# Earlier fills, split and earlier stack loads, and a fifth tile's tasks in the attention stage

### Which function is being tuned?

```python
x = x + xattn(layernorm(x), ctx)     # 16 heads of 16: softmax(q k^T / 4) v, then Wo, bo
x = x + ffn(layernorm(x))

def ffn(x):                          # 8 heads, 64 keys each way, 16 of 4096 experts a head
    x_norm = x * rsqrt(mean(x * x) + eps) * norm_w
    q   = (x_norm @ wq).reshape(B, T, 8, 2, 128)
    sim = einsum('bthpd,hkpd->pbthk', q, keys)
    s1, i1 = top_k(sim[0], 16);  s2, i2 = top_k(sim[1], 16)
    final_scores, pk = top_k(s1[..., :, None] + s2[..., None, :], 16)   # over 256 pairs
    final_idx = (i1 * 64 + i2) at pk
    hidden = gelu(einsum('btd,bthkd->bthk', x_norm, expert_down[final_idx])) * relu(final_scores)
    return einsum('bthk,bthkd->btd', hidden, expert_up[final_idx])
```

### What does the change do?

The ones in the key stacks are filled as pairs of bf16 in one fp32 word and before the first norm's root; the values get only their upper 16 columns filled, after the norm is applied. ScalarE issues the six loads of group 0's key stack, after its fourth projection. SyncE loads the stacks of groups 1 to 3 ahead of or within slots 0 and 1. The fifth tile's first 15 tasks are in slots 16 and 17, its last two in steps 1 and 2 of pass -1; its weights, transpose and store follow at steps 3 and 6 in place of 9 and 13.

```diff
+TWO_ONES = float(np.uint32(0x3F803F80).view(np.float32))
-        for _n in range(FH):
-            choice.setdefault((choice_start(LAST) + (4 + 7 * _n // 2) // 16, (4 + 7 * _n // 2) % 16), []).append((LAST, *TASKS[_n]))
+        for _n in range(len(TASKS) - 2):
+            choice.setdefault((choice_start(LAST) + (4 + 9 * _n // 5) // 16, (4 + 9 * _n // 5) % 16), []).append((LAST, *TASKS[_n]))
-               (4, "yT", (B - 1, 0)), (5, "yT", (B - 1, 1)), (13, "tok", LAST)]
+               (4, "yT", (B - 1, 0)), (5, "yT", (B - 1, 1)), (6, "tok", LAST)]
+        def stack(g, w, s):
+            b, r = g // HG, g % HG
+            tile, n, c = (qst, 0, QPART[s]) if w == "q" else (kst, 1, KPART[s])
+            rows = parts_d[b, n, c, r * HG * DK:(r + 1) * HG * DK, :]
+            return tile[g % 4][s * DK:(s + 1) * DK], rows.rearrange("(h d) t -> d h t", d=DK)
...
-            def load_stacks(g):
+            def load_stacks(g, which=("q", "k")):
                 b, r = g // HG, g % HG
-                for n in (2 * (r // 2), 2 * (r // 2) + 1):
-                    sp.wait_ge(part_wr[n], 16 * (b + 1))
                 if g >= 4:
                     sp.wait_ge(pv_done, 4 * (g - 3))
-                for w, (dst, pick) in enumerate(((qst, QPART), (kst, KPART))):
-                    for s, c in enumerate(pick):
-                        src = parts_d[b, w, c, r * HG * DK:(r + 1) * HG * DK, :].rearrange("(h d) t -> d h t", d=DK)
-                        sp.dma_start(dst[g % 4][s * DK:(s + 1) * DK], src).then_inc(st_ld[g % 4], 16)
+                for w in which:
+                    sp.wait_ge(part_wr[2 * (r // 2) + (w == "k")], 16 * (b + 1))
+                    for s in range(NSLOT):
+                        dst, src = stack(g, w, s)
+                        sp.dma_start(dst, src).then_inc(st_ld[g % 4], 16)
...
             store_parts(0, 1)
-            load_stacks(0)
+            load_stacks(0, ("q",))
             store_parts(0, 2)
             store_parts(0, 3)
+            load_stacks(1)
             for g in range(SLOTS):
                 b, r = g // HG, g % HG
                 if 1 <= g <= NG:
                     relay_max(g - 1)
-                if g + 1 < NG:
+                if g < 2:
+                    load_stacks(g + 2)
+                elif 3 <= g < NG - 1:
                     load_stacks(g + 1)
...
-                if q == 13:
+                if q == 6:
                     store_choice(LAST)
...
+            def set_ones(i):
+                pool.wait_ge(consts, 5 + i)
+                two = kst[i][SK:SK + MR].rearrange("p h t -> p (h t)").bitcast(F32)
+                nc.gpsimd.memset(two, TWO_ONES).then_inc(consts, 1)
+            for i in range(4):
+                set_ones(i)
+            pool.wait_ge(consts, 9)
             first_rstd(0)
-            pool.wait_ge(ln_rstd, 2)
-            for i in range(4):
-                pool.wait_ge(consts, 5 + i)
-                nc.gpsimd.memset(kst[i][SK:SK + MR], 1.0).then_inc(consts, 1)
-            pool.wait_ge(consts, 9)
+            pool.wait_ge(ln_out, 4)
             for i in range(2):
-                nc.gpsimd.memset(v_sb[i], 1.0).then_inc(consts, 1)
+                nc.gpsimd.memset(v_sb[i][:, :, :, DK:32], 1.0).then_inc(consts, 1)
...
-                if q == 9:
+                if q == 3:
                     weight_parts(LAST)
...
             for _, name, index in before:
                 take(name, index)
+                if (name, index) == ("proj", (0, 3)):
+                    act.wait_ge(part_wr[1], 16)
+                    for s in range(NSLOT):
+                        dst, src = stack(0, "k", s)
+                        nc.scalar.dma_start(dst, src).then_inc(st_ld[0], 16)
...
-                if 1 <= q <= len(TASKS) - FH:
-                    choose_experts(LAST, *TASKS[FH + q - 1])
+                if q in (1, 2):
+                    choose_experts(LAST, *TASKS[len(TASKS) - 3 + q])
```

### What does the profiler show before the change?

How to read it: one execution, slowest core, us unless ns; L and a number is a source line. 1 busy time by engine, 2 the same in 40 slices (tenths; PEclk the granted TensorE clock), 3 DMA queues, 4 the chain that set the end, 5 groups by cost and what they waited for, 6 DMA issues and landing times.

```text
span 1186.7 us, 28163 instructions
## 1 busy us (share of the span) xinstructions
PE 1032.1 (87%) x10088; PEld 721.1 (61%) x10088; DVE 951.8 (80%) x4847; ACT 393.8 (33%) x725; POOL 640.9 (54%) x793
## 2 busy tenths in 40 slices
PE   4779989877878676479989989999999999999998
PEld 2434434323313223367878878888888878888887
DVE  4756566989998977999999899999989999953210
ACT  2246655443544353232222222222222222222211
POOL 6340340343021215567777877878777786787511
PEclk9789999888978888679999999999999999999999
DMA  5344324131221102610000000000010000010000
GB/s 169 118 146 124 116 81 127 56 112 47 90 75 43 49 7 105 246 32 6 22 21 21 22 11 26 27 11 27 7 34 22 21 16 16 26 34 8 2 18 10
DMA packets 60347, 63.82 MB, mean 54 GB/s; under 512 B 7184, under 2 KB 56592, under 8 KB 59696
## 3 DMA queue, kind: packets, MB, share of 16 engines
q1 hardware_dynamic: 60208, 62.03, 16.6%
HBM read 42.34 MB, written 19.66 MB: 52 GB/s over the span
## 4 chain that ended last, share of the span: by engine, by line
DVE 38%; PE 36%; POOL 12%; issue 7%; DMA 2%; ACT 2%; SPq 2%; DVEq 0%; POOLq 0%; ACTq 0%
PE bank L1363 33%; POOL mem L848 5%; DVE mem L1318 5%; DVE mem L1273 4%; DVE mem L1209 3%; PE bank L1366 3%; DVE mem L1156 2%; DVE mem L1155 2%; DVE mem L1205 2%; DVE mem L1212 2%; DVE mem L1192 2%; SPq L501 2%; DVE mem L1315 2%; POOL mem L714 1%; DVE mem L1160 1%
## 5 line engine op out<-in xcount | busy, mean ns | idle before, releaser
L1363 PE MATMUL bank<-mem 128*128 128x32 bf16 (+6 forms) x9608 | 983.7, 275 | 107.0 <-DVE mem L1273 34.1
L1363 PEld LDWEIGHTS bank<-mem 128*128 128x128 bf16 (+4 forms) x9608 | 668.8, 122 | 377.0 <-issue 172.4
L848 POOL TENSOR_TENSOR mem<-mem 128x1536 bf16<-128x1536 bf16 x123 | 339.8, 2763 | 137.6 <-DVE mem L1315 137.5
L1273 DVE TENSOR_REDUCE mem<-bank 128x1 f32<-128x512 f32 x256 | 167.8, 683 | 65.7 <-PE bank L1363 64.8
L969 ACT ACTIVATE mem<-bank 128x512 f32<-128x512 f32 x256 | 148.0, 603 | 189.7 <-PE bank L1363 188.9
L1318 DVE TENSOR_TENSOR mem<-mem,bank 128x2048 bf16<-128x2048 bf16 x128 | 155.5, 1215 | 0.0
L1020 ACT COPY mem<-bank 128x512 f32<-128x512 f32 x128 | 74.9, 585 | 120.9 <-PE bank L1363 120.8
L1366 PE MATMUL bank<-mem 128*128 128x128 f32 (+3 forms) x480 | 74.6, 287 | 44.3 <-DVE mem L1073 17.6
L855 POOL TENSOR_TENSOR mem<-mem 128x512 f32<-128x512 f32 x64 | 83.2, 1299 | 50.5 <-ACT mem L1009 50.5
L1366 PEld LDWEIGHTS bank<-mem 128*128 128x128 f32 (+3 forms) x480 | 55.1, 141 | 85.0 <-issue 37.2
L714 POOL TENSOR_TENSOR mem<-mem 128x32 f32<-128x32 f32 (+5 forms) x224 | 45.6, 241 | 105.2 <-DVE mem L1164 105.2
(11 more groups left out here) (105 smaller groups left out, 785.3 us busy)
## 6 DMA issues: line engine op xcount, KB each, us to landing
mem<-parts_d SPq DMA_DIRECT2D x192, 64.0 KB, 2.2
parts_d<-mem SPq DMA_DIRECT2D x16, 384.0 KB, 2.7
mem<-in_L_ffn_expert_down SPq DMA_DIRECT2D x16, 256.0 KB, 2.9
downT_d<-mem SPq DMA_DIRECT2D x16, 256.0 KB, 3.1
mem<-downT_d SPq DMA_DIRECT2D x4, 1024.0 KB, 8.0
mem<-in_L_ffn_expert_up SPq DMA_DIRECT2D x4, 1024.0 KB, 12.2
tok_d<-mem SPq DMA_DIRECT2D x16, 160.0 KB, 1.8
mem<-tok_d SPq DMA_DIRECT2D x16, 160.0 KB, 2.4
```

The lines of the kernel that those rows point to most:

```text
L848: nc.gpsimd.tensor_tensor(ow[q % 2], i0, i1, ALU.mult).then_inc(ow_rdy, 1)
L1273: nc.vector.tensor_reduce(nmx[g % 2][:, i % TB, i // TB:i // TB + 1], psum[n % 3][:, :], AX.X, ALU.max, negate=True).then_inc(s_max, 1)
L1363: return nc.tensor.matmul(o, l, r, start=first, stop=last)
```

### How long did it take before?

| | |
|---|---|
| median of three runs | 1187.69 us |
| profiled execution: own time, span | 1188.53 us, 1186.7 us |
| TensorE, VectorE, GpSimd, ScalarE busy | 87%, 80%, 54%, 33% |
| mean granted clock of TensorE | 0.936 |
| VectorE busy from 427 to 457 us | 16.95 of 30 us |
| VectorE busy from 457 to 468 us | 10.46 of 11 us |
| VectorE busy from 468 to 508 us | 39.36 of 40 us |
| VectorE and TensorE busy from 560 us to the end | 503.03 and 600.82 of 626 us |
| one choose, keys, extract task on VectorE | about 1.25, 2.2 and 1.6 us |

### Did it help?

The kernel now needs 1.8% less time.

The kernel after the change takes 1166.2 us, the median of four runs (1164.49 to 1168.72), against 1187.28 us before on the same chip; the ratio is 0.9823, 95% interval 0.9806 to 0.9839. The profiled execution took 1168.72 us and spans 1166.9 us, 19.8 us less than the span before. A ratio compares all the runs of both kernels, so it can differ a little from the quotient of the two medians.

What follows compares the result with a forecast made beforehand. Waits for fills, first loads and group 3's stacks bound the start, VectorE the stage after the first: 6.3 + 2.5 + 5.2, 14 us, taken as 13, plus 9 is 22 us; 1187.7 - 22 = 1165.7, said 1166, range 1160 to 1174 us.

Steps and rivals of the forecast that it cites:

- The fills: First norm at the start: each of four instructions waits for one GpSimd fill; moving and halving fills gains 6.3 us.
- ScalarE's queue for half of the first stacks: First scores wait for twelve loads SyncE issues in 5.49 us; six on ScalarE's queue save 2.5 us.
- The stacks a slot sooner: Slot 3: with group 3's stacks sooner it waits only for group 1's maxima relay, until 83.3 us; gains 5.2 us.
- The tasks: End of first stage: 10.4 us of tasks fit VectorE's 12.4 us idle; the next, VectorE-bound stage loses 9 us.
- The way to the other side: Moved tasks wait for GpSimd's candidates and keys, delaying the last normalisation some 12 us; about 1191 us; slower chance 0.02.
- A little given back in new waits: Allowance for new waits: 14 us at the start taken as 13, and the final 1165.7 us stated as 1166.

Runs made afterwards that it cites:

- the second kernel measured with two queues: The whole change, with GpSimd's weighing products cut to the first of three parts in steps 2 to 15 of pass -1: 1163.31 us, ratio 0.9783.

### Why was the prediction right, and which terms of it were not?

The change made the kernel 21.1 us faster, from 1187.28 to 1166.2 us (ratio 0.9823, 0.9806 to 0.9839). 1166 us had been forecast, from 13 us at the start and 9 us at the end of the attention stage. The traces give 12.6 and 7.2 us, 19.8 us between the two profiled executions; the other 1.3 us of the 21.1 us are within the spread of executions (four of the new kernel lie between 1164.49 and 1168.72 us). That the time was met to 0.2 us is luck: two terms were 1.3 and 1.8 us too large, one was 0.8 us too small, and the spread filled up the rest.

**The main cause** is three waits that each part took away by itself. In the traces, VectorE's wait for the fills of ones in the first norm was worth 6.2 us, TensorE's wait for the fourth group's stacks (query and key projections read back from DRAM) 6.0 us, and VectorE's tasks taken out of the first pass of the expert stage 7.2 us. Alone, the moved fills gave a kernel of 1182.43 us (ratio 0.9949), the sooner stacks 1183.54 us (0.9962), and the moved tasks 1181.13 us (0.9942), each against 1187.47 us. The product of the three is 0.9854; the whole change has 0.9823. The difference of 0.3% is within what the intervals allow together with the 1.2 us of the first group's stacks, which none of the three holds; that the parts add exactly is not shown.

**The fills: right, 6.3 us expected and 6.2 measured.** The step was that each of the norm's four instructions on VectorE waits for one of GpSimd's four fills. The traces show it at two sizes: four fills of 7.48 us in all gave a norm of 7.65 us, four of 4.06 us gave 4.24 us, and none gave 1.38 us. The statistics of the same input were as fast beside fills as without them (1.40 and 1.41 us). The Trainium skill (SBUF — State Buffer, Who interferes with whom) says that a `tensor_scalar` in a mode with two ports takes a pair of ports that VectorE shares with GpSimd as an exclusive lock, so that the later one to issue is blocked in full; the runs with full and halved fills agree.

**ScalarE's queue for half of the first stacks: the term that was mis-sized, 2.5 us expected and 1.2 measured.** The step was that the first scores wait for twelve loads that SyncE issues one after another in 5.49 us, and that six of them on ScalarE's queue save half of that. Issue did get shorter; what failed is the silent assumption that the loads land as fast as before. The chain of waits shows it, before and then after: the store of the key projections' parts, which the loads must wait for, and the last load (start, duration, what).

```profile
28.16 2.70 DMA parts_d<-mem
...
36.01 2.24 DMA mem<-parts_d
```

```profile
22.20 2.70 DMA parts_d<-mem
...
27.20 3.86 DMA mem<-parts_d
```

From the end of that store to the last load's issue it took 5.15 us before and 2.30 us after, 2.85 us less. But the last load took 3.86 us to land in place of 2.24 us, and 1.2 us were left: the first scores came 7.5 us after the store's end before, and 6.3 us after the change. The last load took 3.85 us in the second kernel measured with two queues, and 2.14 to 2.23 us in the five others measured with one. With six loads on each queue, the DMA engines' share doubled while the rate rose by a sixth. These are the busy times by stretch of the kernel before, and then of the kernel after; the last two columns are the share and the GB/s:

```profile
32.00:34.00 2.00, 0.00 (x0) 0.00 (x0) 1.93 (x3) 0.36 (x2) 1.92 (x3) 1.00 0.51 140
```

```profile
26.00:28.00 2.00, 0.00 (x0) 0.00 (x0) 1.93 (x3) 0.25 (x1) 1.92 (x2) 1.00 1.07 162
```

The median time to landing of these twelve loads went from 2.3 us to 2.9 us on SyncE's queue and 3.9 us on ScalarE's. The next stores, which SyncE issues from 28.09 us on, may have a part in the last of them. The Trainium skill (DMA: Bandwidth & Descriptors, Issuing engines are not separate DMA queues) says that loads from several engines run on the same 16 DMA engines, and that a second issuing engine saves only the time of issue; these rows agree, and 1.6 of the 2.85 us saved went back into slower landing. A rival for the 1.2 us is left: in the new kernel the six query loads no longer wait for the keys' parts and start 1.2 us sooner. All twelve on SyncE's queue from 23.80 us on would, as an estimate from the rows before (5.06 us to the last issue, 2.24 us to land, 0.13 us to the scores), give the first scores at 31.2 us too, and 31.20 us was measured. That kernel wasn't tried, so ScalarE's queue may be worth nothing.

**The stacks a slot sooner: right, 5.2 us expected, 6.0 measured.** The step was that slot 3 of the attention stage waits for its group's stacks, and behind them only for the maxima that come back through DRAM. Before, TensorE was released by the maxima at 82.44 us and by the stacks at 88.48 us. With the stacks alone moved it was released by the maxima, at 81.73 us in an execution that was 1.1 us ahead. The estimate had put the maxima 0.8 us too late. Slot 2's stacks, which also came sooner, were worth nothing: slot 2 had been held by VectorE, and TensorE's idle time before it is 0.35 us before, after, and with the stacks alone moved.

**The tasks: the mechanism right, the size not, 9 us expected and 7.2 measured.** The step was that 10.4 us of VectorE's work, moved from the first pass of the expert stage into its idle time before, shorten that pass by nearly all of it. That the work fits into the 12.4 us of idle time held: the last normalisation was not late. That the pass was bound by VectorE, at 98%, also held, and 11.2 us of busy time left it. The step that failed is that the pass would lose nearly all of it. It lost 7.2 us, both in the whole change and with the tasks moved alone, and VectorE's idle time grew by 4.0 us: it had caught up with the next limit, GpSimd's products of 2.76 us and the coefficients that TensorE makes from them. With those products cut to a third, 6.4 us more went, half of it idle time and half of it instructions of VectorE that had waited out a product. The prediction kept back 1.4 of its 10.4 us for this; it should have been 3.2.

**The way to the other side** was that the moved tasks would wait for GpSimd's candidates and keys and hold up the last normalisation. They didn't: it came 12.61 us sooner, with 1.03 us of idle time before it.

**A little given back in new waits** was 0.7 us in the first three slots; the prediction had kept back 1 us there, for stores that queue behind the stack loads, and 0.3 us in its last figure. Whether waits or the clock took it was not settled. From step 12 of the expert stage's first pass to the end the traces run 19.8 us apart throughout.

### What carries over to other kernels?

Where a cheap VectorE instruction takes several times what the same line takes elsewhere in the trace, look at what GpSimd runs beside it before blaming the input: a fill of constants placed an instruction too late cost 6 us here. Before a second queue is given to a row of loads, count the two parts of the wait apart, from what releases the loads to the last issue, and from there to the last landing: here the first lost 2.85 us and the second grew by 1.6 us. When work is taken off an engine that is 98% busy, find the hand-over that binds next, and credit the move only down to there. Idle time before a late event is free room, but the stage that loses the work gives back less than the work's length.

### What did the runs show of the hardware?

- A fill on GpSimd is paid by the element and not by the byte: 2048 bf16 took 1.87 us (7.48 us for four) and the same bytes as 1024 fp32 words 0.99 us (3.96 us for four). 2048 fp32 on 128 partitions took 1.80 us (3.59 us for two).
- Two normalising instructions of VectorE, 0.81 us beside short products on GpSimd, took 2.46 us beside full ones, and a product of VectorE with two inputs in SBUF took 2.89 us beside a full one, 1.18 us beside a short one, and 0.95 us with none beside it. Such instructions count as busy, so a share of 98% holds blocked time: VectorE's busy time fell by 3.4 us with the same instructions when the products were cut to a third.
- Six loads of 64 KB on each of two queues landed later than twelve on one: the last took 3.86 and 3.85 us in the two kernels with two queues, and 2.14 to 2.24 us in the six with one.
- Where the clock is low differs between executions, and with it where a gain shows. With the fills alone, the granted clock was 0.50 (1.2 GHz) at 449.9 to 455.3 us, right behind the attention stage, where it was 1.00 (2.4 GHz) before, and 2.2 us of that profile's lead were lost there; the kernel with the tasks moved and their transpose and store left late lost 2 us at the same place in the same way. TensorE had waited in turn for ScalarE and VectorE ahead of it, for 0.80 and 0.90 us, in these two and in the kernel before. What made the clock fall in two of them was not settled.
